# Two last batches of a fused token, text, attention and expert kernel: inverse roots and squares on VectorE, GpSimd left with scatters, first expert weights loaded ahead of the rows

**Profiler page.** How to read it: one execution, slowest core, us unless ns; L and a number is a source line. 1 busy time by engine, 2 the same in 40 slices (tenths; PEclk the granted TensorE clock), 3 DMA queues, 4 the chain that set the end, 5 groups by cost and what they waited for, 6 DMA issues and landing times.

```text
span 2896.7 us, 53875 instructions
## 1 busy us (share of the span) xinstructions
PE 2292.6 (79%) x18477; PEld 1637.2 (57%) x18477; DVE 1997.6 (69%) x4497; ACT 1602.2 (55%) x4030; POOL 1266.0 (44%) x1143
## 2 busy tenths in 40 slices
PE   4999999999999999589988888888870376666663
PEld 3766666666666666357766666677660133333332
DVE  4666767677666767567888888888863276666664
ACT  1455555555555555346766676667661266555553
POOL 1001101011001100001677777777778577777777
PEclk8999999999999999778887888788875688888886
DMA  3322322223222232100122111211111133332221
GB/s 87 88 82 75 88 77 82 84 77 87 77 82 85 76 87 80 58 12 24 36 50 52 38 35 43 44 32 31 28 29 17 46 93 86 82 86 73 62 64 28
DMA packets 211237, 178.31 MB, mean 62 GB/s; under 512 B 104151, under 2 KB 189382, under 8 KB 211031
## 3 DMA queue, kind: packets, MB, share of 16 engines
q1 hardware_dynamic: 176151, 158.92, 20.1%
q0 software_dynamic: 34880, 16.62, 3.1%
HBM read 114.99 MB, written 73.50 MB: 65 GB/s over the span
## 4 chain that ended last, share of the span: by engine, by line
PE 25%; issue 23%; POOL 21%; DVE 19%; ACT 7%; DMA 4%; POOLq 1%; DVEq 0%; SPq 0%; ACTq 0%
PE PS L558 20%; POOL slots_scratch L1222 16%; DVE TS L1312 5%; POOL out L1252 4%; DMA out<-OE,IDX 3%; ACT S L968 3%; PE PS L626 3%; ACT PR L968 2%; DVE SB_ L1339 2%; DVE mx L1338 2%; DVE SB_ L1336 2%; PE PS L605 1%; ACT L968 1%; DVE QT L1738 1%; POOL rr L1236 1%
## 5 line engine op out<-in xcount | busy, mean ns | idle before, releaser
L1222 POOL DMA_INDIRECT slots_scratch<-ROW,SLOT x432 | 538.9, 1248 | 129.6 <-issue 129.6
L1252 POOL DMA_INDIRECT out<-OE,IDX x436 | 458.6, 1052 | 151.4 <-issue 117.0
L968 ACT ACTIVATE S<-PS,b2c 128x448 f32<-128x448 f32 (+1 forms) x560 | 316.5, 628 | 143.9 <-PE PS L558 143.9
L1312 DVE SCALAR_TENSOR_TENSOR TS<-S,PA 128x448 f32<-128x448 f32 x448 | 273.9, 632 | 109.2 <-ACT S L968 99.5
L558 PE MATMUL PS<-WQ,XNT 64*119 64x128 f32 x2592 | 298.8, 338 | 19.4
L968 ACT ACTIVATE RX<-R 126x64 f32<-126x64 f32 x436 | 156.3, 429 | 267.5 <-DMA WE<-experts_scratch 267.5
L1209 POOL COPY XB<-XNt 77x128 f32<-77x128 f32 x96 | 31.3, 326 | 603.6 <-PE PS L558 504.9
L558 PE MATMUL PS<-H,w2c 64*128 64x224 f32 x2240 | 289.7, 387 | 0.0
L558 PEld LDWEIGHTS PS<-WQ,XNT 64*119 64x119 f32 x2592 | 221.5, 215 | 106.5 <-PE PS L558 70.8
L1196 POOL TENSOR_TENSOR strs<-st,halfneg 77x8 f32<-77x8 f32 (+1 forms) x25 | 42.1, 1685 | 479.4 <-DVE st L1285 479.4
L558 PE MATMUL PS<-TS,w3c 128*64 128x224 f32 x2240 | 232.5, 354 | 0.0
(11 more groups left out here) (236 smaller groups left out, 5239.6 us busy)
## 6 DMA issues: line engine op xcount, KB each, us to landing
PA<-in_x_pad SPq DMA_DIRECT2D x224, 145.0 KB, 2.9
PB<-in_x_pad SPq DMA_DIRECT2D x224, 116.0 KB, 2.8
WE<-experts_scratch SPq DMA_DIRECT2D x109, 193.5 KB
slots_scratch<-zeros SPq DMA_DIRECT2D x96, 178.5 KB, 2.7
R<-slots_scratch SPq DMA_DIRECT2D x109, 133.9 KB
X<-h_scratch SPq DMA_DIRECT2D x16, 803.2 KB
out<-ROW SPq DMA_DIRECT2D x16, 803.2 KB
h_scratch<-OT SPq DMA_DIRECT2D x112, 112.0 KB, 1.9
```

The lines of the kernel that those rows point to most:

```text
L968: return nc.scalar.activation(o, i, f, **kw)
L1222: gp.indirect_dma_start(out=slots_d[:, :], out_offset=bass.IndirectOffsetOnAxis(ap=SLOT[par][:, j:j + 1], axis=0), in_=ROW[par][:, j, :], ...
L1252: gp.indirect_dma_start(out=out_rows, out_offset=bass.IndirectOffsetOnAxis(ap=IDX[q][:, k4:k4 + 1], axis=0), in_=OE[q][:, k4, :], in_offse ...
L1312: ve.scalar_tensor_tensor(TS[0:m, c, :].rearrange("p (r w) -> p r w", w=HW), S[0:m, c, :].rearrange("p (r w) -> p r w", w=HW), 1.0, views( ...
```

**Timings so far.**

- median of 3 runs: 2909.7 us
- the profiled execution: its own time / its span: 2898.77 / 2896.7 us
- TensorE busy: 2292.6 us (79%)
- VectorE busy: 1997.6 us (69%)
- ScalarE busy: 1602.2 us (55%)
- GpSimd busy: 1266.0 us (44%)
- mean granted TensorE clock: 0.865 of full speed
- chain that ended last, largest shares: PE 25%, issue 23%, POOL 21%, DVE 19%
- of it, L1222 (scatter to slots) / L1252 (scatter to output) / L1236 (`rr3`): 16% / 4% / 1%

**Reference program.**

```python
h = tok(x)                      # per image: 3x3 unfold, relu(W1), sigmoid gate (W2), mix (W3): 56*56 rows
h = concat([h, txt(x_txt)])     # + 77 text rows of a 6-layer encoder -> (16, 3213, 64)
h = h + attn(layernorm(h))      # linear attention; its output goes through rmsnorm:
                                #   y / max(||y||, 1e-12) * g * 8
h = h + ffn(layernorm(h))       # 8 experts, one expert for each row (argmax of the gate):
    logits = layernorm(h) @ gate_w + gate_b
    idx    = argmax(softmax(logits)); pos = running count of that expert's rows
    buf[idx, pos] = row         # kept only while pos < capacity
    y = (relu(buf @ w1 + b1) @ w2 + b2)[idx, pos] * prob
```

**Modification.** For the steps `b >= 16` (the two with no new batch to start), VectorE computes `rr2` and `rr3` by a shift, a subtraction and three Newton rounds, 11 operations on 119x27 values each, in place of three `pow`s of GpSimd. In step 16 the squares of the last batch are split: ScalarE makes 18 of 27 in one go, VectorE the other 9 rows with an addition, a multiplication and a sum. SyncE reads the first four tile numbers and issues those tiles' weight loads before it waits for the scatters, and after it only the four row loads.

```diff
+        MOST_ACT = 18
+        def is_last(b):
+            return isinstance(b, int) and b >= NB
...
-            def load_r(i, q):
-                tile = sp.value_load(used_d[bass.ds(i, 1), 0:1], min_val=0, max_val=E * TILES_E - 1)
-                e = tile // TILES_E
-                if not isinstance(i, int) or i >= 4:
-                    sp.wait_ge(z["e_o"], i - 3)
+            def tile_number(i):
+                return sp.value_load(used_d[bass.ds(i, 1), 0:1], min_val=0, max_val=E * TILES_E - 1)
+            def load_experts(tile, q):
+                sp.dma_start(WE[q][:, :], experts_d[tile // TILES_E]).then_inc(e_in[q], 16)
+            def load_rows(tile, q):
                 sp.dma_start(R[q][:, :, :].rearrange("p j c -> p (j c)"),
                              slots_f[bass.ds(tile * (ST * RW), ST * RW)].rearrange("(p f) -> p f", p=SP_)
                              ).then_inc(e_in[q], 16)
-                sp.dma_start(WE[q][:, :], experts_d[e]).then_inc(e_in[q], 16)
+            def load_r(i, q):
+                tile = tile_number(i)
+                sp.wait_ge(z["e_o"], i - 3)
+                load_rows(tile, q)
+                load_experts(tile, q)
...
             sp.wait_ge(z["u_st"], 16)
+            firsts = [tile_number(q) for q in range(4)]
+            for q in range(4):
+                load_experts(firsts[q], q)
             for par in range(2):
                 sp.wait_ge(scat[par], 16 * CH * (NB // 2) + 16)
             for q in range(4):
-                load_r(q, q)
+                load_rows(firsts[q], q)
...
# ScalarE
-                if j1 == CH:
+                if j1 in (CH, MOST_ACT):
                     last.then_inc(z["p_v2s"], 1)
...
-                    if post2 and g == 0:
+                    if post2 and g == 0 and b <= NB:
                         square_h2(par, 13, 20)
...
-                        square_h2(1 - par, 0, 7)
+                        square_h2(1 - par, 0, 7 if b < NB else MOST_ACT)
...
-                    if post2 and g == 0:
+                    if post2 and g == 0 and b <= NB:
                         square_h2(par, 20, CH)
-                    if post1 and g == 6:
+                    if post1 and g == 6 and b < NB:
                         square_h2(1 - par, 7, 13)
...
# GpSimd
-                if post1:
+                if post1 and not is_last(b):
                     pool.wait_ge(z["p_ss"], b)
                     gp.tensor_tensor(rr2[:, :], vv2[:, :], halfneg[0:CP, 0:CH], ALU.pow).then_inc(z["p_pow"], 1)
...
-                if post1:
+                if post1 and not is_last(b + 1):
                     pool.wait_ge(z["p_v3"], b)
                     gp.tensor_tensor(rr3[:, :], vv3[:, :], halfneg[0:CP, 0:CH], ALU.pow).then_inc(z["p_pw3"], 1)
...
# VectorE
+            tail = Chain(dve, z["tl"], 0)
+            def inverse_root(o, v):
+                n = nt[:, 0:CH]
+                tail.after(ve.tensor_scalar(o.bitcast(I32), v.bitcast(I32), 1, None, ALU.logical_shift_right))
+                tail.after(ve.tensor_scalar(o.bitcast(I32), o.bitcast(I32), -1.0, MAGIC, ALU.mult, ALU.add))
+                for _ in range(3):
+                    tail.after(ve.tensor_tensor(n, o, o, ALU.mult))
+                    tail.after(ve.scalar_tensor_tensor(n, n, -0.5, v, op0=ALU.mult, op1=ALU.mult))
+                    tail.after(ve.scalar_tensor_tensor(o, n, 1.5, o, op0=ALU.add, op1=ALU.mult))
...
-                        ve.tensor_scalar(vv3[:, :], vv3[:, :], 1.0 / C, LN_EPS, ALU.mult, ALU.add
-                                         ).then_inc(z["p_v3"], 1)
+                        o = ve.tensor_scalar(vv3[:, :], vv3[:, :], 1.0 / C, LN_EPS, ALU.mult, ALU.add)
+                        if is_last(b):
+                            tail.after(o)
+                            inverse_root(rr3[:, :], vv3[:, :])
+                        else:
+                            o.then_inc(z["p_v3"], 1)
...
-                        ve.tensor_scalar(vv2[:, :], vv2[:, :], 1e-24, None, ALU.max).then_inc(z["p_ss"], 1)
+                        o = ve.tensor_scalar(vv2[:, :], vv2[:, :], 1e-24, None, ALU.max)
+                        if is_last(b):
+                            tail.after(o)
+                            inverse_root(rr2[:, :], vv2[:, :])
+                        else:
+                            o.then_inc(z["p_ss"], 1)
...
                         dve.wait_ge(z["p_ms"], b)
+                        if is_last(b):
+                            rest = SQ3[:, MOST_ACT:CH, :]
+                            shape = [CP, CH - MOST_ACT, C]
+                            tail.after(ve.tensor_tensor(rest, row1[:, MOST_ACT:CH, 0:C],
+                                                        bc(ms[:, MOST_ACT:CH].unsqueeze(2), shape), ALU.add))
+                            tail.after(ve.tensor_tensor(rest, rest, rest, ALU.mult))
+                            tail.after(ve.reduce_sum(vv3[:, MOST_ACT:CH], rest, AX))
```

More of the change, by code:

```diff
@@ L282, in early_fusion @@
             p_lg p_d p_ex p_rt p_tri p_slot p_es p_t2 p1 p2 o_st s_sc0 s_sc1 crd
-            e_in0 e_in1 e_in2 e_in3 e_x e_xt e_xc e_h e_hm e_ym e_yc e_yb e_y e_o ed wpk u_count u_mm ud u_out u_st e_s0 e_s1 e_s2 e_s3""".split()
+            e_in0 e_in1 e_in2 e_in3 e_x e_xt e_xc e_h e_hm e_ym e_yc e_yb e_y e_o ed tl wpk u_count u_mm ud u_out u_st e_s0 e_s1 e_s2 e_s3""".split()
         z = {n: sem(n) for n in names}
@@ L1606, in batch @@
                     if post2 and g == 2:
-                        dve.wait_ge(z["p_pw3"], b - 1)
+                        if not is_last(b):
+                            dve.wait_ge(z["p_pw3"], b - 1)
                         ve.tensor_tensor(row2[:, :, C], ms[:, :], rr3[:, :], ALU.mult)
@@ L1667, in batch @@
                     if post1 and g == 5:
-                        dve.wait_ge(z["p_pow"], b)
+                        if not is_last(b):
+                            dve.wait_ge(z["p_pow"], b)
                         dve.wait_ge(z["p_yg"], b)
```

**Estimate beforehand.** The prediction took GpSimd's queue to set the pace where the change acts: 13.9 us for powers plus 1.7 for the hand-over minus 1.0 for added squares gives 14.6 us, from 2909.7 to 2895.1 us, between 2890 and 2902.

**After the run.** Change in run time: -0.77%.

The change makes the kernel faster: 2887.5 us (2884.1 to 2892.6, 4 runs) against 2910.8 us (4 runs of the kernel before beside them), a ratio of 0.9923 with a 95% interval of 0.9905 to 0.9941, so some 22 us less. The profiled execution of the change took 2884.1 us with a span of 2882.3; that of before was 14.4 us longer in span.

The account below looks back on a forecast made before the run.

Parts of the forecast that it names:

- Each power costs GpSimd 4.6 us, three make 13.9: GpSimd's queue through the last two batches: taking one power out gives back about 4.6 us, three give 13.9 us, none hidden.
- VectorE does not become the limit: Last batches: 11 small VectorE operations add 2.6 us, less than the power took; last slots ready some 15 us early.
- The added squares on VectorE cost GpSimd about 1 us: Last batch's squares: added VectorE work slows a scatter, as one beside a large operation took 3.03 us, not 1.1.
- The hand-over gives 1.7 us: Start of third stage: tile-number reading and weight issue leave the path; only rows must land, about 1.7 us earlier.
- The third stage is GpSimd's too, so an earlier start moves the end by as much: Third stage: 436 scatters of 1.05 us limit it, idle time almost all issue, so an earlier start carries through fully.
- The strongest way to end slower: Some 36 added VectorE operations each delay scatters 0.5 us or more, or slots come late: about 2912 us; slower, chance 0.03.

**Why the direction and the main mechanism held, and one term and the range did not.**

The prediction was 2895.1 us, 14.6 less, with a range of 2890 to 2902; the sum was 13.9 us for three powers, 1.7 for the hand-over to the third stage (from the start of the last scatter to the first output scatter), less 1.0 for a collision of the added squares with a scatter. The first comparison measured 2887.5 us, outside that range, 22 us less by its ratio.

The main cause of the gain is GpSimd's own time in the queue of the last scatters. GpSimd issues the 81 scatters of the last three batches in a row there, none waits for anything, and the third stage starts only when the last has landed; three powers of 4.67 us stood between them. With the roots moved and nothing else the kernel took 14.8 us less (ratio 0.9949, 0.9934 to 0.9964), and the stretch, from the `rr2` power ahead of these scatters to the start of the last one, fell from 136.7 to 121.2 us. With the whole change in place and three powers of constants put back as ballast, for which nobody waits, the stretch was 134.8 us again and the kernel 0.12% under the one before, with an interval that takes in no difference.

Step by step:

- *Each power costs GpSimd 4.6 us, three make 13.9.* Right: the time between the scatters fell by 13.8 us.
- *VectorE does not become the limit; a root takes an estimated 2.6 us there, and the last batch's slots come some 15 us early.* Right in kind: 2.5 us and 19 us.
- *The added squares on VectorE cost GpSimd about 1 us.* This is the term that failed. Its own size was 0.3 us: with the split of the squares alone undone the stretch of scatters is 121.1 us, with it 121.5 and 121.4. The multiplication of the squares ran beside a scatter that took its plain 1.08 us, in both profiles of the change; the 0.3 us are two later scatters beside the small operations that make the last batch's slots. And the sum put at nothing what the change does to the collisions that were there before. All stretching of the 81 scatters above 1.08 us was 7.1 us before and 5.8 after, so collisions gave 1.4 us in place of costing 1.0. Before, the VectorE operation that had waited for the `rr2` power began just ahead of the first scatter behind that power and stretched it to 3.03 us, and its two neighbours stretched scatters to 2.34 and 1.74; after, the three operations follow one another and the scatters take 2.44, 1.94 and 1.80. The prediction took the 3.03 us as a warning against more work on VectorE and did not ask what would become of that collision itself. The Trainium skill (SBUF — State Buffer, "Who interferes with whom") says that a VectorE instruction with two SBUF inputs contends with a GpSimd instruction that reads SBUF, and that `tensor_reduce` on trn2 never does. The traces agree for operations of 1728 elements per partition and more (the scatter ended 0.9 to 1.0 us after them) and for the reductions (1.08 us beside them). For the multiplication of 576 elements it went by the moment: a scatter that began 0.03 us behind it took 1.08 us and the multiplication 0.82 in place of 0.76; with the ballast powers in the queue a scatter began 0.42 us into it and took 1.35 us.
- *The split of the squares* had no term for a gain in the sum, and has none: with it alone undone GpSimd still waits for nothing.
- *The hand-over gives 1.7 us.* Nearly right, but the two pieces that were named, reading a tile number (0.66 us) and issuing the weights behind the rows (0.65), add to 1.3; the rows also land in 2.10 us where the weights took 2.65. ScalarE starts on the first tile 2.3 us sooner after the last scatter (4.72 against 6.99 us), and the first output scatter comes 2.1 us sooner, or 1.9 in the second profile. Part of that last figure is luck with TensorE's clock. With the early loads of the first weights alone ScalarE gained 2.1 us but the output only 0.8, since TensorE stayed at its lower clock level for longer in the first tile. Over all profiles the hand-over took 17.8 to 19.2 us with the early weights and 19.8 to 20.8 without them.
- *The third stage is GpSimd's too, so an earlier start moves the end by as much.* Right as far as the traces go: it lies between 594.3 and 599.4 us in all eight profiles, in no order that follows the edits, and in the order of the time that GpSimd was busy in its 436 output scatters (455.9 to 461.0 us). Of GpSimd's 151.4 us of idle time ahead of these scatters before, 117.0 were issue, so "almost all" was too much.

So the sum should have been about 17.3 us (13.8 + 1.4 + 2.1) and not 14.6; 2.7 us were missed, 2.4 of them the collisions. That alone would have given 2892.4 us, inside the range; the rest of the miss is in the start and the range. I took the 2909.7 us of three runs as a fixed start, and forecast a time from it with 5 us below. In 29 later runs the same kernel had a median of 2905.5 us and went from 2898.0 to 2913.4; the changed kernel came to 2888.5 in a second comparison, 17.0 us less by the medians and 19.2 by the ratio. With 17.3 us shown in the traces, the part of the first 22 us beyond it is best put down to that spread, though this is argued and not shown, for two reasons: the kernel before was 5.3 us higher in the first comparison, and the stretches outside the last scatters and the hand-over moved by several us among kernels that are the same there. The first stage, untouched in all, ended between 1206.9 and 1222.4 us. The intervals of the two comparisons go from 17.2 to 27.7 us and from 12.5 to 25.9 us; both take in 17.3, and both leave room for several us more in the change than the traces show. That stays open.

The strongest way to end slower, VectorE's 36 added operations each holding a scatter up, did not happen: beside the chains of an inverse root a scatter took 1.08 to 1.10 us in both profiles of the change.

**What to carry to other kernels.**

Where a queue of one engine ends a stage without a wait, every instruction taken from it is worth its start-to-start cost, and a ballast instruction that nobody waits for shows that it is the time and not the dependence. Ask of every collision in the trace before whether the change will keep it, move it or dissolve it, before adding a new one to the sum. Two medians of three or four runs of a kernel that spreads over 15 us can stand 5 us off: cut the traces at fixed events, and give the range the spread of the kernel before as well as the doubt about the change.

**What the runs showed of the hardware.**

The moment at which the granted clock rises after idling is not the same from run to run. TensorE stands nearly still through the last scatters and restarts with the third stage at 0.50; in the 4 us that begin 10 us after the last scatter it was granted 0.80 and 0.75 in the two profiles of the change, 0.75 with the ballast powers, and 0.50 with the early weights alone and with the split undone, whose third stage starts on the same code as the change's. At 0.80 the first 16 matmuls of the second layer took 2.76 us and the hand-over 17.8; at 0.50 they took 3.92 or 3.93 us and the hand-over 19.1 or 19.2. In the kernels without the early weights the first tile starts some 2 us later after the last scatter, so the same 4 us are not the same work there: 0.58 and 0.56 in the two profiles of the kernel before, 0.50 with the roots alone. Why the rise came when it did was not tried.

The length of the first stage, whose TensorE is 90% busy, went with the clock too, in all eight profiles: TensorE was busy for 1080.9 us where the stage ended first (1206.9 us) and for 1100.1 us where it ended last. With a mean of 0.97 granted it ended at 1208.6 us, and with 0.95 at 1222.4 us, in the profile with the roots alone:

```profile
0.00:1208.60 1208.60, 1082.92 (x10311) 794.54 (x10311) 813.15 (x1619) 610.35 (x1157) 118.95 (x243) 0.97 0.29 81
```

```profile
0.00:1222.30 1222.30, 1100.09 (x10311) 807.28 (x10311) 812.79 (x1619) 610.70 (x1157) 119.50 (x243) 0.95 0.29 80
```

(the second line is that of the roots alone, the first that of the kernel before; columns as above). TensorE was busy 17 us longer with the same 10311 matmuls, and the stage ended 13.7 us later.
